# Second attention: fp32 scores in two 64-row, 128-column calls per row of tiles instead of four quadrant calls

## The edit

The loop over the two halves of a tile of queries is gone. One call for each head now has all 128 queries stationary, on the 64 rows of the array that belong to the head and on all 128 columns. It writes all 128 partitions of the head's bank. For the first attention (one head of 128) the new loop makes the same call as the old branch.

```diff
         def pe_scores(pe, A, u, par, qt):
             n = (qt + 1) * P
-            if A.H == 1:
-                mm = nc.tensor.matmul(scores_at(qt, 0), qT[:, par, bass.ts(qt, P)], kT[:, par, 0:n], start=True, stop=True)
-            else:
-
-                for half in range(2):
-                    for h in range(2):
-                        d = slice(h * A.DK, (h + 1) * A.DK)
-                        q = slice(qt * P + half * 64, qt * P + half * 64 + 64)
-                        mm = nc.tensor.matmul(scores_at(qt, h)[half * 64:half * 64 + 64, :], qT[d, par, q], kT[d, par, 0:n],
-                                              start=True, stop=True)
+            for h in range(A.H):
+                d = slice(h * A.DK, (h + 1) * A.DK)
+                mm = nc.tensor.matmul(scores_at(qt, h), qT[d, par, bass.ts(qt, P)], kT[d, par, 0:n], start=True, stop=True)
             mm.then_inc(A.s, 1)
```

## The computation

```python
xn = _layernorm(x, axis=-1)
# second attention: H, DQK, DV = 16, 64, 64
q = jnp.einsum('ntc,hdc->nhtd', x_q, w_q)
k = jnp.einsum('ntc,hdc->nhtd', x_q, w_k)
v = jnp.einsum('ntc,hdc->nhtd', x_q, w_v)
a = jnp.einsum('nhtd,nhsd->nhts', q, k) / math.sqrt(q.shape[3])
a = jnp.where(causal_forbidden[None, None], -jnp.inf, a)
a = jax.nn.softmax(a, axis=3)
y = jnp.einsum('nhts,nhsd->nthd', a, v).reshape(a.shape[0], t, -1)
attn = y @ w_o
# the layer adds attn and a top-2 mixture of 8 experts to x
```

## The kernel as it stood

| what | value |
|---|---|
| time, median of 3 runs | 673.71 us (672.22 to 674.32) |
| the profiled execution: its own time, its span | 676.91 us, 675.1 us |
| TensorE matmul (PE) busy | 642.6 us, 95% |
| TensorE weight load (PEld) busy | 421.7 us, 62% |
| VectorE (DVE) busy | 469.7 us, 70% |
| ScalarE (ACT) busy | 418.0 us, 62% |
| mean granted TensorE clock | 0.987 |
| second attention, 555 to 640 us | PE busy 85.00 of 85.00 us, granted clock 1.00 |

### One profiled run, no edit

How to read it: one execution, slowest core, us unless ns; L and a number is a source line. 1 busy time by engine, 2 the same in 40 slices (tenths; PEclk the granted TensorE clock), 3 DMA queues, 4 the chain that set the end, 5 groups by cost and what they waited for, 6 DMA issues and landing times.

```text
span 675.1 us, 16342 instructions
## 1 busy us (share of the span) xinstructions
PE 642.6 (95%) x4716; PEld 421.7 (62%) x4717; DVE 469.7 (70%) x1756; ACT 418.0 (62%) x1140; POOL 193.6 (29%) x317
## 2 busy tenths in 40 slices
PE   5999999998999999999999799999889999999996
PEld 3666777766675656565656376766656565656563
DVE  5474555547938887777777688888857676767675
ACT  3433443356547676767676576666666777776763
POOL 1044000057200057500000056666667690000000
PEclk9899999999889999999999799999999999999999
DMA  9991111115820001100000011111112100000001
GB/s 290 288 268 44 40 44 43 32 39 149 321 64 1 2 32 52 52 0 0 0 0 0 19 41 51 51 47 50 33 37 55 52 0 0 0 0 0 1 18 47
DMA packets 47873, 38.23 MB, mean 57 GB/s; under 512 B 4883, under 2 KB 41555, under 8 KB 47702
## 3 DMA queue, kind: packets, MB, share of 16 engines
q1 hardware_dynamic: 44326, 31.20, 15.4%
q0 software_dynamic: 3072, 6.30, 3.2%
q10 hardware_dynamic: 432, 0.20, 0.1%
HBM read 25.35 MB, written 12.33 MB: 56 GB/s over the span
## 4 chain that ended last, share of the span: by engine, by line
PE 70%; DVE 16%; issue 6%; ACT 5%; DVEq 1%; DMA 1%; POOL 1%; POOLq 0%; ACTq 0%
PE bank L415 11%; PE bank L400 11%; PE bank L452 10%; PE bank L352 7%; PE bank L373 5%; PE bank L477 5%; DVE sm L1051 4%; PE bank L733 3%; ACT sm L1003 3%; PE bank L720 3%; PE bank L718 2%; PE bank L747 2%; PE bank L748 2%; PE bank L757 2%; DVE hst L1029 2%
## 5 line engine op out<-in xcount | busy, mean ns | idle before, releaser
L563 ACT ACTIVATE pr<-sm,nmax 128x128 f32<-128x128 f32 (+3 forms) x272 | 149.9, 552 | 26.4 <-DVE nmax L624 24.7
L624 DVE CUSTOM_DVE_ANT_0 sm<-bank,maskw 128x128 f32<-128x128 f32 (+3 forms) x272 | 121.3, 488 | 14.5 <-issue 11.6
L644 DVE SCALAR_TENSOR_TENSOR resid<-bank,rinv,resid 128x128 f32<-128x128 f32 x264 | 74.1, 342 | 55.2 <-PE bank L477 48.4
L569 ACT ACTIVATE prT<-bank 128x512 f32<-128x512 f32 x100 | 58.3, 583 | 81.7 <-PE bank L415 81.6
L415 PE MATMUL bank<-ident,pr 128*128 128x128 f32 x680 | 97.6, 281 | 4.2 <-DVE prT L430 2.1
L415 PEld LDWEIGHTS bank<-ident,pr 128*128 128x128 f32 x680 | 74.6, 142 | 38.5 <-issue 19.3
L400 PE MATMUL bank<-kT,qT 64*64 64x128 f32 (+3 forms) x1024 | 91.9, 451 | 0.0
L452 PE MATMUL bank<-prT,vv 128*64 128x128 f32 (+3 forms) x512 | 76.0, 439 | 0.0
L733 PE MATMUL bank<-wreg,hT 128*128 x496 | 69.5, 283 | 3.4 <-DVE moe_rows L1061 2.8
L452 PEld LDWEIGHTS bank<-prT,vv 128*64 128x64 f32 x512 | 31.7, 136 | 55.0 <-issue 55.0
L733 PEld LDWEIGHTS bank<-wreg,hT 128*128 128x128 f32 x496 | 60.1, 191 | 8.4 <-issue 5.3
(11 more groups left out here) (200 smaller groups left out, 1077.7 us busy)
## 6 DMA issues: line engine op xcount, KB each, us to landing
moe_rows<-sorted SPq DMA_DIRECT2D x62, 64.0 KB, 1.8
made<-moe_rows SPq DMA_DIRECT2D x62, 64.0 KB, 1.6
sorted<-zeros SPq DMA_DIRECT2D x1, 2560.0 KB, 16.2
wreg<-in_L_ffn_W_dram SPq DMA_DIRECT2D x1, 2048.0 KB, 11.4
wreg<-in_L_ffn_b_dram SPq DMA_DIRECT2D x1, 2048.0 KB, 15.9
wreg<-in_L_ffn_w_gate_dram SPq DMA_DIRECT2D x1, 1792.0 KB, 8.9
wreg<-in_L_ffn_w_up_dram SPq DMA_DIRECT2D x1, 1792.0 KB, 13.2
wreg<-in_L_ffn_w_down_dram SPq DMA_DIRECT2D x7, 256.0 KB, 7.4
```

The costliest lines, as they stand in the source:

```text
L563: nc.scalar.activation(pr[:, par, h, q_off(qt):q_off(qt) + n], sm[:, qt % 2, h, 0:n], ACT.Exp, bias=nmax[:, par, c:c + 1], scale=-1.0, acc ...
L569: copy_turned(A, g, lambda d, s: nc.scalar.activation(d, s, ACT.Copy)).then_inc(A.tc[g], 1)
L624: nc.vector.tensor_tensor_reduce(sm[:, qt % 2, h, 0:n], scores_at(qt, h), maskw[:, T - n:T], A.scale, 3e38, ALU.add, ALU.min, nmax[:, par, ...
L644: ins = nc.vector.scalar_tensor_tensor(t, out_bank(A, h)[:, bass.ts(qt, P)], rinv[:, 2 * qt + h:2 * qt + h + 1], t, ALU.mult, ALU.add)
```

## On the chip

The kernel now needs 0.6% more time.

| what | before | after |
|---|---|---|
| time, median | 673.82 us (5 runs, 672.22 to 674.32) | 677.51 us (5 runs, 676.81 to 678.66) |
| ratio after / before | | 1.006, 95% interval 1.0045 to 1.0076 |
| profiled execution: its own time, its span | 676.91 us, 675.1 us | 676.81 us, 675.0 us |
| PE busy, PEld busy | 642.6, 421.7 us | 642.8, 427.9 us |
| one unit of the second attention | 11.20 us | 11.31 us |

The two profiled executions have the same span although the medians are 3.7 us apart. The profiled execution of the kernel before lost time ahead of the place where the change repeats: its third projection of queries and keys starts at 205.5 us, that of the kernel after at 202.0 us, and from 175 to 215 us its mean granted clock was 0.96 against 1.00. From there on the kernel after gives its lead back, unit by unit.

What follows compares the result with a forecast made beforehand. TensorE was taken to bound the kernel; a shorter stagger in three score blocks, less part for a longer first load, gave 0.07 us net per unit, 2.2 us over 32 units: 671.5 us, 8 times in 10 between 668.3 and 674.5.

Steps and rivals of the forecast that it cites:

- a shorter stagger: Start of each score block: last start 0.12 us behind the first, not 0.16, saving 0.04 to 0.05 us per block.
- TensorE bounds the second attention: Second attention: its matmuls carry the chain of waits, the scores alone 11% of the span.
- All four quadrant calls ran at once before: Row 3 of the scores: eight records take 1.09 us, where four calls one after the other would take 3.4 us.
- every column streams at the old rate: Score calls: the two new calls still stream every column, in 853 ns, if both heads run at once.
- Halving the calls: Score blocks: half the calls does not mean half the time, as all columns must still stream.
- the size of one load: Score blocks: 26 ns for each quadrant load, from eight in 0.21 us, and 61 ns for each 64*128 load.
- a first load that was 35 ns longer: Start of each score block: the longer first load may give back part of the stagger's saving.
- The other side: Score blocks: longer first load not hidden, 0.04 us more in 96 blocks, about 677 us; slower by over 0.3%, chance 0.13.
- short rows become load-bound: Short score rows: second half of the way to no gain or slower, beside the longer first load not being hidden.

## Review

### Why the prediction was wrong

The forecast was 671.5 us, a gain of 2.2 us by a shorter stagger (the later start of the later calls) at the start of each block of scores. The kernel takes 677.51 us, 3.7 us more than before. The main cause: the first weight load of each block is not hidden behind other work, and with 128 stationary columns in place of 64 it takes 0.053 us longer.

**What held.** TensorE bounds the second attention: the three score blocks of a unit (rows 0 and 1 together, row 2, row 3) became 0.11 us longer together, and so did the unit, one pair of heads of one batch. All four quadrant calls ran at once before, the two calls run at once now, and every column streams at the old rate: row 3, the scores against 512 keys, is 512 columns in two passes, 853 ns, in both kernels. Halving the calls did not halve the time, as forecast.

**The step that failed: the stagger and the size of one load.** The prediction took 26 ns for a quadrant's load, an eighth of the 0.21 us that eight loads took, and so put the start of the last quadrant 0.16 us behind the first; with the two new calls it put the second start 0.12 us behind the first. So a block was to win 0.04 to 0.05 us, and a first load that was 35 ns longer was to take only part of that back. The division was wrong, because the loads of different parts of the array run side by side. The timeline of the kernel before, at the first 30 ns of row 3 and then at its second pass:

```profile
579.22 0.15 PEld L400 LDWEIGHTS bank<-kT,qT 64*64 64x64 f32 x4 [0.17 <-issue]
579.22 0.66 PE L400 MATMUL bank<-kT,qT 64*64 64x512 f32 x4
```

```profile
579.70 0.61 PE L400 MATMUL bank<-kT,qT 64*64 64x512 f32 x4
```

Four loads of 129 ns each fit into 0.15 us, so they start within 20 ns of each other; the four matmuls of the first pass start together too, and those of the second pass 0.480 us later. The same two moments in the kernel after:

```profile
578.26 0.19 PEld L394 LDWEIGHTS bank<-kT,qT 64*128 64x128 f32 x2 [0.17 <-issue]
578.26 0.70 PE L394 MATMUL bank<-kT,qT 64*128 64x512 f32 x2
```

```profile
578.79 0.60 PE L394 MATMUL bank<-kT,qT 64*128 64x512 f32 x2
```

Here the second pass starts 0.533 us after the first. A pass streams 512 columns in 427 ns, so about 0.053 us went by before streaming began with 64 stationary columns and about 0.106 us with 128: the first load alone, twice the columns, twice the time. The record of that load grew as much, from 129 to 183 ns. Against these 0.053 us stands a stagger that fell only from some 20 to 7 ns, so a block gains 0.013 us and loses 0.053 us. The net is +0.04 us, as measured in each of the three blocks of a unit, where the forecast of 0.07 us less per unit had some -0.02 us.

**The main cause, shown.** The first weight load of each score block, three in each of 32 units, stands in the open, and with 128 columns it takes some 0.053 us longer. With only 72 of the 128 queries of a tile stationary, the scores of the others left out and all else kept, the kernel took 673.62 us, and the loss was gone; with 64 stationary, 672.72 us. In row 3 the second pass then started 0.49 and 0.48 us after the first. These two runs also write fewer partitions; but the row of 256 columns, which follows the row of 128 columns in its block and is written to all 128 partitions, took 376 ns a record before and 377 ns after, so only what begins a block pays. When the scores of rows 0 and 1 were moved behind the output projection, which has the array in the same 64-row, 128-column shape, their first load was issued before the projection's last one and so was hidden. From the start of the projection to the next block the two calls then took 1.90 us, and quadrants in the same place 2.05 us; this difference holds the gap ahead of the load as well as the load. Both moved kernels lost far more elsewhere (697.32 us with two calls and 699.24 us with quadrants, with overlapping intervals); a unit took 11.84 against 11.92 us.

**Why nothing hides it.** Each score block follows and precedes blocks of another shape (the turns of the probabilities on 128\*128, the product with the values on 128\*64), and the weight loads stand idle for 0.17 us before each, in both kernels. Between the value projection and the turns, both on 128\*128, there is no such gap. The Trainium skill, page "TensorEngine Tiling (Array Packing)", section "Key Properties", says that changing the tiling mode, not just the tile, drains TensorE, and that different tiles can load and multiply in parallel. The trace agrees with both, by that gap of 0.17 us and by the four loads within 0.15 us. The Trainium skill, page "TensorE: Matmul & The Clock Gate", section "Step-by-step: what each phase is for", says that the time of a load goes with its columns and not with its rows. The trace agrees: 0.053 us for 64 columns and 0.106 us for 128, and in the kernel before a load record of the values, on 128 rows and 64 columns, has 136 ns beside the 131 ns of the scores, on 64 rows and 64 columns.

**The other side was named, at 0.13.** The prediction's way to a slower time was a longer first load that is not hidden, 0.04 us more in 96 blocks, ending at about 677 us. That is the price that was measured. Of its second half, that short rows become load-bound, no row shows a sign, as row 3 lost as much as the short rows that begin a block, and the row of 256 columns lost nothing. The prediction gave this side 0.13 and took nearly all of the 0.17 us by which row 3 outlasts its streaming for the stagger. By the starts in the trace, some 0.05 us of it are the first load, 0.02 us the stagger, and the remaining 0.09 us pass between the last streamed column and the first load of the next block.

### What to carry to other kernels

Two calls on 64 rows and 128 columns stream as fast as four on quadrants, so the number of calls is no gain in itself. Where a block of small matmuls has another array shape than its neighbours, look for idle weight loads ahead of it: here its first load was then paid in full, by its stationary columns, and small stationary tiles that load side by side started sooner. Before blocks are regrouped by shape, see which copies they had been covering: moving the scores of rows 0 and 1 behind the output projection cost over 0.5 us per unit, far more than the hidden load was worth.

### What the runs showed of the hardware that was not expected

Weight loads of the four quadrants run side by side: four of 129 ns each take 0.15 us together. A weight load can be issued ahead of another call's load where the array's shape stays the same: with the scores moved behind the output projection, the first load of the scores, for head 0, was issued at 577.20 us, ahead of the last load of the projection, for head 1, at 577.24 us.
